# Another order of the head in a fused gated attention and mixture-of-experts kernel: two batches ahead of the second gates, unread wide products, and a second bank for states

**Profile.** One profiled execution on the slowest core, in us unless ns is written; L12 is line 12 of the kernel. 1 busy time (PEld: TensorE's weight loads), 2 busy tenths in 40 slices (PEclk: granted clock), 3 DMA queues, 4 the chain that ended last, 5 costly groups with the idle time before them and its releaser, 6 DMA issues. The chain is left out here.

```text
span 153.9 us, 4090 instructions
## 1 busy us (share of the span) xinstructions
PE 130.5 (85%) x1379; PEld 95.3 (62%) x1379; DVE 132.2 (86%) x511; ACT 82.2 (53%) x159; POOL 63.4 (41%) x129
## 2 busy tenths in 40 slices
PE   0384593579999998799999999978999999999991
PEld 0263483435775665355687767756777878778770
DVE  4699999679598889999989999999999997796773
ACT  3269198468044116727899805795873244744320
POOL 8319326198988568975923122426200000000000
PEclk9999567559999879999999999999999999999999
DMA  4999366021111002000000000000200020002002
GB/s 145 286 271 229 71 169 159 12 44 33 19 38 42 9 18 51 8 8 0 0 4 6 0 0 4 0 0 0 75 0 0 2 72 0 2 0 72 0 0 68
DMA packets 13284, 7.38 MB, mean 48 GB/s; under 512 B 1696, under 2 KB 12976, under 8 KB 13264
## 3 DMA queue, kind: packets, MB, share of 16 engines
q1 hardware_dynamic: 12816, 6.83, 18.2%
q10 hardware_dynamic: 448, 0.30, 0.6%
HBM read 4.83 MB, written 1.05 MB: 38 GB/s over the span
## 5 line engine op out<-in xcount | busy, mean ns | idle before, releaser
L1500 DVE SCALAR_TENSOR_TENSOR xs<-bank,comb,xs 128x128 f32<-128x128 f32 x128 | 35.9, 342 | 5.5 <-PE bank L1015 5.4
L1015 PEld LDWEIGHTS bank<-w,hh 128*128 128x128 f32 x280 | 35.5, 191 | 6.4 <-issue 1.6
L1015 PE MATMUL bank<-w,hh 128*128 128x128 f32 x280 | 37.3, 278 | 0.6 <-DVE xs L1500 0.4
L996 PE MATMUL bank<-xnT,w 128*128 128x512 f16 x120 | 31.5, 379 | 0.9 <-DVE hh L1481 0.9
L653 ACT ACTIVATE hh<-bank 128x512 f32<-128x512 f32 x36 | 21.0, 594 | 19.6 <-PE bank L996 19.4
L960 PEld LDWEIGHTS bank<-vx,ct 64*64 64x64 f32 x512 | 16.2, 134 | 4.3 <-issue 2.7
L960 PE MATMUL bank<-vx,ct 64*64 64x17 f32 x512 | 17.8, 208 | 0.2 <-DVE ct L1336 0.2
L996 PEld LDWEIGHTS bank<-xnT,w 128*128 128x128 f16 x120 | 11.3, 98 | 8.2 <-issue 1.7
L409 POOL TENSOR_TENSOR kw<-vx,tok 128x128 f32<-128x128 f32 x32 | 12.6, 425 | 5.8 <-DVE tok L1326 3.4
L916 PE MATMUL bank<-qblk,kT 128*64 128x512 f16 x96 | 14.2, 410 | 0.6 <-issue 0.4
L1336 DVE SCALAR_TENSOR_TENSOR ct<-bank,dd 128x512 f32<-128x512 f32 x16 | 10.9, 685 | 2.0 <-PE bank L916 1.6
(11 more groups left out here) (135 smaller groups left out, 232.6 us busy)
## 6 DMA issues: line engine op xcount, KB each, us to landing
xs<-in_x SPq DMA_DIRECT2D x4, 256.0 KB, 5.7
cx<-in_ctx SPq DMA_DIRECT2D x4, 256.0 KB, 6.0
qblk<-qT SPq DMA_DIRECT2D x32, 32.0 KB, 2.0
w<-in_w SPq DMA_DIRECT2D x2, 512.0 KB, 4.5
mr<-in_mr SPq DMA_DIRECT2D x2, 384.0 KB, 7.1
out<-xs SPq DMA_DIRECT2D x3, 256.0 KB, 2.3
gl<-in_gl SPq DMA_DIRECT2D x1, 384.0 KB, 5.3
mr<-pm SPq DMA_DIRECT2D x12, 8.0 KB, 1.9
```

Of the source, the lines that this page charges most:

```text
L996: ins = pe.matmul(pH[e % 2][:, :], w12[:, u, e], xnT2[:, f % 2, v], start=(i == 0), stop=(i == 2))
L1015: ins = pe.matmul(pO[n % 2][:, t * P:(t + 1) * P], hh[:, e, t * P:(t + 1) * P], w2[:, e], start=True, stop=True)
L1500: ins = V.scalar_tensor_tensor(ob[:, a], src[:, t * P:(t + 1) * P], comb[:, f % 2, t, e:e + 1], (ob if e else x2)[:, a], ALU.mult, ALU.add)
```

**Timings so far.**

| what | before |
|---|---|
| time, median of 3 runs (lowest to highest) | 155.36 us (155.21 to 156.38) |
| the profiled execution's own time | 155.67 us |
| its span | 153.9 us |
| TensorE (PE) busy | 130.5 us, 85% |
| VectorE (DVE) busy | 132.2 us, 86% |
| ScalarE (ACT) busy | 82.2 us, 53% |
| GpSimd (POOL) busy | 63.4 us, 41% |
| chain that ended last, by engine | PE 28%, DVE 11%, issue 2% |

**Reference program.**

```python
itilde = einsum('bsd,hd->bhs', concat([q, k, v]), Wi_w) + Wi_b
ftilde = einsum('bsd,hd->bhs', concat([q, k, v]), Wf_w) + Wf_b
csum   = cumsum(log_sigmoid(ftilde))
Dtilde = where(tril, csum[i] - csum[j], -inf) + itilde[j]
max_d  = max_j(Dtilde);  D = exp(Dtilde - max_d)
Ctilde = (qh @ kh.T) * D / sqrt(16)
H      = Ctilde @ vh / (maximum(abs(sum(Ctilde)), exp(-max_d)) + 1e-6)
x      = x + headnorm(H) * gn_w + gn_b
x      = x + moe(layernorm(x))   # 8 experts, top 2, and a gated shared expert
```

**Patch.**

- The first gates are taken from their bank ahead of the second normalisation, and the rest of the part 0 chain stands ahead of low parts, of the router's split and of the second gates on VectorE, ScalarE and TensorE. The turns of the second gates come after the first scores, their factors after the pairs of batch 2.
- ScalarE normalises group 3 (VectorE did), and clears the last plane of `qblk` (GpSimd did). GpSimd clears plane 2 ahead of the first root.
- The DMA queue sends the rows of part 0 ahead of the experts' weights, the three planes of the maximum ahead of the gates' planes.
- States of batches 1 and 3 go to `pX` in place of `pC`. The two `pO` banks swap roles for scores and factors.
- `keep_busy(n)` issues n products of 128 x 128 by 128 x 512 in f16 into `pS`; nobody reads them. There are 26 in all.

Only the line that names the new semaphore `zeros_last` is left out here.

```diff
 
+        def states_bank(b):
+            return pX if b < EARLY and b % 2 else pC
+
         def scores_bank(b, t):
-            return pO[0] if b < EARLY and t else pS
+            return pO[1] if b < EARLY and t else pS
 
         QBANK = (pH[0], pO[0], pH[0], pO[0])
         CBANK = (pH[1], pO[1], pH[1], pO[1])
         ROWS = (pP, pO[0])
-        FACT = (pC, pO[1])
+        FACT = (pC, pO[0])
 
...
                 if i % 2:
-                    sp.wait_ge(zeros_late, QB - 1)
+                    sp.wait_ge(zeros_late, 2)
+                    sp.wait_ge(zeros_last, 1)
                 else:
...
             q_planes(0, 1)
+            m_rows(0)
+            m_row(0)
+            g_rows(0)
+            g_rows(1)
+            load_up()
             load_down()
-            load_up()
-            g_rows(0)
-            m_rows(0)
-            g_rows(1)
-            m_row(0)
             q_planes(1, 0)
...
             clear_planes(1)
+            clear_planes(2)
             root(0)
             shift(0)
             root(1)
             root(2)
             shift(2)
-            clear_planes(2)
-            clear_planes(3)
             root(3)
+            shift(3)
             g_planes(0)
...
 
+            def clear_last_planes():
+                act.wait_ge(consts_in, 16)
+                A.activation(qblk[:, QB - 1].rearrange("p a h s -> p (a h s)").bitcast(f32),
+                             one.to_broadcast([P, 2 * H * S // 2]), ACT.Copy, scale=0.0).then_inc(zeros_last, 1)
+
             def exp_table():
...
             exp_table()
+            clear_last_planes()
             ctx_high(0)
...
             normalise(2)
+            magnitude(0)
+            softplus(0)
             q_high(1)
             ctx_high(3)
-            magnitude(0)
+            normalise(3)
             q_copy(1)
-            softplus(0)
             q_high(2)
+            factors(0)
             centred(2)
-            centred(3)
+            floor_factor(0)
             q_high(3)
             q_copy(2)
-            factors(0)
+            centred(3)
             q_copy(3)
-            floor_factor(0)
+            decay(0, 0)
+            decay(0, 1)
             magnitude(1)
             softplus(1)
-            decay(0, 0)
-            decay(0, 1)
-            factors(1)
             decay(1, 0)
             decay(1, 1)
+            factors(1)
             floor_factor(1)
...
                 if hf:
-                    pe.wait_ge(vx_ready, NG)
+                    pe.wait_ge(gg_ready, 2)
                 else:
...
                 elif t:
-                    pe.wait_ge(gg_ready, 2)
+                    pe.wait_ge(vx_ready, NG)
                 scored[0] += 1
...
                 k = b % 2
+                out = states_bank(b)
                 pe.wait_ge(kw_ready, b + 1)
-                if b:
-                    pe.wait_ge(ti_ready, b)
+                if b == 0:
+                    pe.wait_ge(tok_ready, 1)
+                elif b == 1:
+                    pe.wait_ge(gtok_ready, 2)
                 else:
-                    pe.wait_ge(tok_ready, 1)
-                pe.matmul(pC[:, 0:3 * HW], cx[:, b * TPB], kw[:, k, 0:3].rearrange("p n h v -> p (n h v)"),
+                    pe.wait_ge(ti_ready, b - 1 if b <= EARLY else b)
+                pe.matmul(out[:, 0:3 * HW], cx[:, b * TPB], kw[:, k, 0:3].rearrange("p n h v -> p (n h v)"),
                           start=True, stop=False)
-                pe.matmul(pC[:, 2 * HW:3 * HW], cx[:, b * TPB + 1], kw[:, k, 3].rearrange("p h v -> p (h v)"),
+                pe.matmul(out[:, 2 * HW:3 * HW], cx[:, b * TPB + 1], kw[:, k, 3].rearrange("p h v -> p (h v)"),
                           start=False, stop=True).then_inc(state_done, 1)
...
                     a = b * S + n * C
-                    ins = pe.matmul(pC[half * C:(half + 1) * C, t * HW:(t + 1) * HW], qT[:, a:a + C],
+                    ins = pe.matmul(states_bank(b)[half * C:(half + 1) * C, t * HW:(t + 1) * HW], qT[:, a:a + C],
                                     cst[:, k, n - 1].rearrange("p h v -> p (h v)"), start=True, stop=True)
...
 
+            def keep_busy(n):
+                for _ in range(n):
+                    pe.matmul(pS[:, :], kT2[:, 0, 0:P], kT2[:, 0, 0:GRP * P], start=True, stop=True)
+
             def xn_turn(f):
                 pe.wait_ge(xn_ready, 2 * (f + 1))
                 if f == 0:
-                    pe.wait_ge(gtok_ready, 2)
+                    pe.wait_ge(ti_ready, EARLY)
                 else:
...
                     pe.wait_ge(ffn_in, 16 * 4)
+                    pe.wait_ge(tok_ready, 2)
+                else:
                     pe.wait_ge(ct_ready, TPB * EARLY)
-                else:
-                    pe.wait_ge(tok_ready, 2)
                 if n < NF * NS - 1:
...
             gates(0, 0)
+            turn_gates(0)
             turn_q(1)
             turn_ctx(3)
-            turn_gates(0)
             turn_q(2)
+            keep_busy(10)
             gates(1, 1)
             centre(2)
+            turn_q(3)
+            keep_busy(4)
+            turn_factors(0)
             centre(3)
-            turn_q(3)
+            keep_busy(4)
             gates(1, 2)
             gates(1, 3)
-            turn_gates(1)
-            turn_factors(0)
+            keep_busy(4)
             pairs(0, 0)
             pairs(0, 1)
             states(0)
+            scores(0, 0)
+            turn_gates(1)
+            scores(0, 1)
             pairs(1, 0)
             pairs(1, 1)
-            scores(0, 0)
+            states(1)
             inter(0)
-            scores(0, 1)
-            turn_factors(1)
-            states(1)
             intra(0, 0)
             scores(1, 0)
             intra(0, 1)
             scores(1, 1)
             inter(1)
+            intra(1, 0)
+            intra(1, 1)
+            keep_busy(4)
             pairs(2, 0)
             pairs(2, 1)
-            intra(1, 0)
-            intra(1, 1)
+            turn_factors(1)
             scores(2, 0)
...
             scores(3, 0)
+            states(3)
             scores(3, 1)
-            states(3)
             intra(3, 0)
...
                 V.tensor_tensor(cst[:, b % 2].rearrange("p n h v -> p n (h v)"),
-                                pC[:, 0:3 * HW].rearrange("p (n m) -> p n m", n=3),
+                                states_bank(b)[:, 0:3 * HW].rearrange("p (n m) -> p n m", n=3),
                                 mask.rearrange("p (o m) -> p o m", o=1).to_broadcast([P, 3, HW]),
...
                     dve.wait_ge(y_ready, b)
-                V.tensor_tensor(ti[C:P, 0], pC[C:P, 0:HW].rearrange("p (h v) -> p h v", h=H),
+                src = states_bank(b)
+                V.tensor_tensor(ti[C:P, 0], src[C:P, 0:HW].rearrange("p (h v) -> p h v", h=H),
                                 over(tok[C:P, T_WQ, b, :], VW), ALU.mult)
-                V.tensor_tensor(ti[:, 1], pC[:, HW:2 * HW].rearrange("p (h v) -> p h v", h=H),
+                V.tensor_tensor(ti[:, 1], src[:, HW:2 * HW].rearrange("p (h v) -> p h v", h=H),
                                 over(tok[:, T_WQ + 1, b, :], VW), ALU.mult).then_inc(ti_ready, 1)
...
             q_low(0)
+            ctx_low(2)
+            gate_tokens(0)
             normalise(1)
-            ctx_low(2)
             stats(3)
-            gate_tokens(0)
             moments(3)
-            q_low(1)
-            ctx_low(3)
             forget(0)
-            normalise(3)
             cumulate(0)
-            q_low(2)
             log_gate(0)
             running_max(0)
+            q_low(1)
+            m_high(0)
+            m_low(0)
+            max_of_decay(0)
+            q_low(2)
+            ctx_low(3)
             q_low(3)
-            m_high(0)
+            token_factors(0)
             gate_tokens(1)
-            max_of_decay(0)
-            m_low(0)
+            masked_states(0)
+            weigh_scores(0, 0)
             forget(1)
-            token_factors(0)
+            weigh_scores(0, 1)
             cumulate(1)
-            split_router()
             log_gate(1)
+            masked_states(1)
             running_max(1)
+            between(0)
             m_high(1)
-            masked_states(0)
+            weigh_scores(1, 0)
+            m_low(1)
             max_of_decay(1)
-            m_low(1)
-            weigh_scores(0, 0)
-            between(0)
-            weigh_scores(0, 1)
+            sums(0)
+            weigh_scores(1, 1)
+            between(1)
+            denominator(0)
+            variance(0)
+            sums(1)
             token_factors(1)
-            masked_states(1)
-            weigh_scores(1, 0)
-            sums(0)
-            denominator(0)
-            weigh_scores(1, 1)
-            variance(0)
-            between(1)
             refine_root(0)
-            sums(1)
             weigh_scores(2, 0)
             weigh_scores(2, 1)
+            masked_states(2)
             denominator(1)
-            masked_states(2)
+            split_router()
```

(3 more changed lines are left out.)

**Outcome.** Run time went up by 5.2%.

The changed kernel takes 164.0 us, the median of four runs (163.16 to 164.07), beside 155.57 us for the kernel before; the ratio is 1.052, 95% interval 1.047 to 1.058. The change was forecast to be faster.

What follows compares the result with a forecast made beforehand. The prediction took the kernel's end as set by work and its head by waits. Scores of batch 2 some 2 to 3 us earlier, mostly kept by the tail, gave 155.4 less about 2.6, 152.8 us, range 150.2 to 155.6.

Steps and rivals of the forecast that it cites:

- The first pairs come about 4 us earlier: Head: chain 2 to 5 us shorter on VectorE, queue 1 to 2 us; first pairs at 26.5 to 28 us.
- The second gates cost about 1 us of turns: Between the first scores, where TensorE is already full: the moved second gates cost about 1 us of turns.
- The unread products cost 0.22 us each at full clock: 26 products, 5.6 us in all, double at clock 0.50; 22 in the head, mostly idle time; last four 0.9 us.
- The scores of batch 2 start 2 to 3 us earlier: After the head: these scores, at 45.99 us before, start some 2 to 3 us earlier; the tail keeps most.
- The strongest way to the other side: Second gates' chain on VectorE ends late, batch 2 pairs wait for planes: 157.0 us; slower by over 1%, chance 0.14.
- the forecast gain: Whole kernel: about 2.6 us off 155.4, to 152.8 us; faster by over 1%, chance 0.64.

**Why the prediction was wrong.**

The main cause of the 5%: the change made batches 0 and 1 early, but not the second gates that all the others need. Their tokens came at 26.81 us, before at 26.66 us. TensorE ran out of work at 37.7 us and waited 2.37 us; behind the wait its granted clock was 0.58 and 0.50 from 40 to 50 us; and the turn of the second factors stood behind all this, so that their tokens were there at 46.92 us in place of 38.43 us. With this turn moved ahead and nine unread products in the wait, the changed kernel took 157.0 us beside 156.58 us, a ratio of 1.000 (0.993 to 1.007), where it was 1.052 (1.047 to 1.058) without; with the turn moved alone it was 1.018 (1.006 to 1.029).

- *The first pairs come about 4 us earlier, at 26.5 to 28 us.* Right: 27.58 us, 4.03 us earlier (26.69 to 28.86 us in five other kernels with the same head). The first gates' tokens no longer stood behind the second normalisation, which itself took 1.11 us for four operations in place of 4.09 us for three. The forecast did not have this second gain. In the kernel before, GpSimd cleared planes for 3.54 us from 13.08 us on, during these operations; in the changed kernel it was idle then. That this is the reason is likely, but no run separates it.
- *The second gates cost about 1 us of turns between the first scores.* The turns took 0.65 us, so the size held, but this is the first step that failed: the price of a gate chain is not TensorE's turns. It is when its result is there, and the sum had nothing for that. The forecast did not ask when the chain could start. The trace of the kernel before has the tokens at 26.66 us, behind gate products that end at 26.09 us; in the changed kernel these products end at 26.77 us.
- *The unread products cost 0.22 us each at full clock, in idle time but for the last four, 0.9 us.* The size of one held in the head (ten in 2.32 us). The last four ran at the low clock and took 1.82 us, twice the term. Without any products the ratio was 1.034 (1.027 to 1.041), and the clock fell to 0.53 from 40 to 45 us all the same.
- *The scores of batch 2 start 2 to 3 us earlier, and the tail keeps most of it.* Wrong: they started 0.82 us later, took 2.77 us in place of 1.49 us, and the first turn of the experts' tokens was 7.25 us late. The forecast took the stretch behind the first pairs as fixed work that only moves. It has a second input, the second factors, and a clock. The clock alone: with 24 more unread products in three waits, no other work moved, the kernel took 159.17 us, ratio 1.022 (1.013 to 1.030), and the stretch from the values of batch 1 to the end of the scores of batch 2 took 5.61 us in place of 9.54 us.
- *The strongest way to the other side: the pairs of batch 2 wait for their planes, 157 us.* The right chain at the wrong place and too small. No wait stood ahead of these pairs. TensorE waited ahead of the values of batch 1 for sums that VectorE took behind that chain; then the late tokens held GpSimd for 5.71 us, which held VectorE's statistics to 56.24 us in place of 50.99 us, and TensorE waited 2.66 and 1.32 us more behind these. The lateness of these later waits goes with the tokens, their length does not: with the second factors turned ahead alone, the tokens came 5.94 us earlier and the waits were 1.45 and 1.28 us; with the first wait filled besides, they were 2.38 and 1.29 us, but the first of them ended at 56.35 us in place of 59.99 us.

The section "What's actually happening" of the Trainium skill's page "TensorE: Matmul & The Clock Gate" says that the half clock is the default and that activity releases it. The trace agrees: the windows of the kernel with filled waits show 1.00 where those of the changed kernel show 0.58 and 0.50. By that rule a wait that an early head runs into costs more than its own length, which the forecast left out.

Open: putting the whole second chain back ahead of the first scores did not help (163.59 us, ratio 1.045, with 5.30 us of waiting for the factors), but that kernel also waited 1.21 us for weights that the new queue order sends later, so how much of it is place alone was not separated. Nor does the kernel with the turn moved ahead and the wait filled give the forecast gain: its ratio is 1.000, not below, and it still has the two later waits and a clock of 0.50 from 60 to 65 us. Whether these eat the gain, or the new banks and the queue's order take some of it, no run separates.

**What to carry to other kernels.**

When two chains feed a stage, making one early buys only the time until the other is needed; look up in the trace when the second can start before counting the first one's gain. Where a result releases a long queue of fixed order on another engine, put its turn ahead of work that nobody is waiting for. And a wait moved from an idle head into a dense stretch costs itself and the slow products behind it, so compare the clock of the same products in both traces.

**What the runs showed of the hardware.**

More work made the kernel faster: 24 unread products in TensorE's waits brought the ratio from 1.052 to 1.022, with a granted clock of 1.00 in every window from 20 to 100 us of the profiled execution. With the sums of batch 0 moved ahead on VectorE instead, the clock fell to 0.65 from 40 to 45 us, behind waits of 1.42 and 0.40 us. The length of a wait does not decide alone, though: behind a wait of 1.32 us in the kernel with the 24 products it stayed at 1.00, and in the kernel before it was 0.74 from 50 to 55 us, behind a wait of 0.28 us.

Small VectorE operations can slow down beside a busy GpSimd. One refinement of a 128x16 root takes 0.17 us at 47.39 us in the changed kernel, where GpSimd is idle, and 1.78 us in the kernel with the second factors turned ahead, where it ends (48.98 us) together with four GpSimd operations of 2.55 us that began at 46.41 us. The Trainium skill's page "SBUF — State Buffer", section "Who interferes with whom", has it that a VectorE instruction with two SBUF inputs contends with a GpSimd instruction that reads SBUF; this trace agrees, as both inputs of that refinement lie in SBUF.
